# Value products of the second sequence moved behind the next scores, and routing of eight sequences at a time in a loop of four pairs

## The edit

Two things. In TensorE's list the last two value units of sequence 1 move from the end of the step to the next step, behind the scores of its sequence 0; the key projection is cut in two halves around `untranspose`, and the second half of the query projection goes behind `subtract_max`. ScalarE accordingly takes the norm of the pair `s + 2` ahead of the copy of the output of `s - 1`. And the routing takes eight sequences (four pairs) at once, so each of its instructions is issued in every fourth step with twice the elements; the loop's body has four steps in place of two, over the same 48 steps. To make room in SBUF, `band` is kept once and broadcast over the heads, `same_as` has one buffer for both ranks, and `mark` shares memory with `marks`.

```diff
-        with eng.Fori(6, PAIRS // 2 - 2) as i:
-            step(Pair(i, 0))
-            step(Pair(i, 1))
+        with eng.Fori(3, PAIRS // 4 - 1) as i:
+            for c in range(4):
+                step(Pair(i, c))
...
-    def quad(s, lag):
+    def octet(s, lag):
 
         n = s - lag
-        return n if n.par == 1 and n.real else None
-
-    def four(a, n):
-
-        return a[:, bass.ds((n - 1).n * 2, 4)]
+        return n if n.c % 4 == 3 and n.real else None
+
+    def eight(a, n):
+
+        return a[:, bass.ds((n - 3).n * 2, 8)]
...
         def step(s):
+            if (s + 2).real:
+                normed(s + 2)
             if (s - 1).real:
                 copy_out_t(s - 1, 1)
-            if (s + 2).real:
-                normed(s + 2)
...
         def find_first(n):
-            dve.wait_ge(M["exp_done"], n.half + 1)
-            dve.tensor_reduce(four(total, n), four(scaled, n), AX_X, ALU.add).then_inc(M["total_done"], 1)
-            dve.tensor_reduce(four(prob[:, 0], n), four(scaled, n), AX_X, ALU.max).then_inc(M["first_done"], 1)
+            dve.wait_ge(M["exp_done"], n.oct + 1)
+            dve.tensor_reduce(eight(total, n), eight(scaled, n), AX_X, ALU.add).then_inc(M["total_done"], 1)
+            dve.tensor_reduce(eight(prob[:, 0], n), eight(scaled, n), AX_X, ALU.max).then_inc(M["first_done"], 1)
...
-                                     band[near, :, far], start=False, stop=False, skip_group_check=True)
+                                     band[near, far].rearrange("p (o q) -> p o q", o=1).broadcast_to([64, 4, 64]), start=False, stop=False, skip_group_check=True)
...
             if s.real:
                 scores(s, 0)
             if (s - 1).real:
+                values_unit(s - 1, 1, 2)
+                values_unit(s - 1, 1, 3)
+            if (s + 1).real:
+                key_projection(s + 1, 0)
+            if (s - 1).real:
                 untranspose(s - 1, 1)
             if (s + 1).real:
-                key_projection(s + 1)
-                query_projection(s + 1, 0)
+                key_projection(s + 1, 1)
             if s.real:
                 turn_max(s, 0)
             if (s + 1).real:
-                query_projection(s + 1, 1)
+                query_projection(s + 1, 0)
             if (s - 1).real:
                 attention_t(s - 1)
             if s.real:
                 subtract_max(s, 0)
+            if (s + 1).real:
+                query_projection(s + 1, 1)
+            if s.real:
                 values_unit(s, 0, 0)
...
             if s.real:
                 values_unit(s, 1, 1)
-                values_unit(s, 1, 2)
-                values_unit(s, 1, 3)
-            if quad(s, 8):
-                rank(s, quad(s, 8))
+            if octet(s, 8):
+                rank(s, octet(s, 8))
```

More of the change, by code:

```diff
@@ L65, in n @@
     def n(self):
-        return self.i * 2 + self.c
+        return self.i * 4 + self.c
     @property
@@ L73, in half, with oct @@
     def half(self):
-        return self.i + self.c // 2
+        return self.i * 2 + self.c // 2
     @property
     def beyond(self):
-        return self.i * 2 + self.c - PAIRS if isinstance(self.i, int) else None
+        return self.i * 4 + self.c - PAIRS if isinstance(self.i, int) else None
     @property
     def real(self):
-        return not isinstance(self.i, int) or 0 <= self.i * 2 + self.c < PAIRS
+        return not isinstance(self.i, int) or 0 <= self.i * 4 + self.c < PAIRS
     def landed(self):
         return (self.half + 1) * 16
+    @property
+    def oct(self):
+        return self.i + self.c // 4
 def attention_block(nc, ctx, T, D):
@@ L135, in attention_block @@
     tb = sb("tb", [P, DIM])
-    band = sb("band_sb", [P, 4, SEQ], BF16)
+    band = sb("band_sb", [P, SEQ], BF16)
     qmask = sb("qmask_sb", [P, 2])
@@ L176, in attention_block @@
     ones_b = sb("ones_b", [P, P], BF16)
[L177 to L182, removed]
+    peak = sb("peak", [P, 8])
+    same_as = sb("same_as", [P, 8, EXPERTS])
+    rest = sb("rest", [P, 8, EXPERTS])
+    marks = sb("marks", [P, TOPK, 8, EXPERTS], BF16)
+    mark = marks[:, 0]
+    ranked = sb("ranked", [P, TOPK, 8, EXPERTS])
     CH = T["chunks"]
@@ L217, in run @@
             step(Pair(0, c))
-        with eng.Fori(6, PAIRS // 2 - 2) as i:
-            step(Pair(i, 0))
-            step(Pair(i, 1))
+        with eng.Fori(3, PAIRS // 4 - 1) as i:
+            for c in range(4):
+                step(Pair(i, c))
         for c in range(PAIRS - 4, PAIRS + 9):
             step(Pair(0, c))
-    def quad(s, lag):
+    def octet(s, lag):
         n = s - lag
-        return n if n.par == 1 and n.real else None
-    def four(a, n):
-        return a[:, bass.ds((n - 1).n * 2, 4)]
+        return n if n.c % 4 == 3 and n.real else None
+    def eight(a, n):
+        return a[:, bass.ds((n - 3).n * 2, 8)]
     def each(a):
-        return a.rearrange("p (b o) -> p b o", o=1).broadcast_to([P, 4, EXPERTS])
-    every = rev[:].rearrange("p (o e) -> p o e", o=1).broadcast_to([P, 4, EXPERTS])
+        return a.rearrange("p (b o) -> p b o", o=1).broadcast_to([P, 8, EXPERTS])
+    every = rev[:].rearrange("p (o e) -> p o e", o=1).broadcast_to([P, 8, EXPERTS])
     block = ctx.enter_context(nc.Block())
@@ L368, in less_peak @@
         def less_peak(n):
-            pool.wait_ge(M["peak_done"], n.half + 1)
-            pool.tensor_tensor(four(scaled, n), four(logits, n), each(peak[:]), ALU.subtract).then_inc(M["less_done"], 1)
+            pool.wait_ge(M["peak_done"], n.oct + 1)
+            pool.tensor_tensor(eight(scaled, n), eight(logits, n), each(peak[:]), ALU.subtract).then_inc(M["less_done"], 1)
         def code_of(n, k):
             same, done, read = (("same1_done", "code1_done", "expert1_done"), ("same2_done", "code2_done", "expert2_done"))[k]
-            pool.wait_ge(M[same], n.half + 1)
-            wait_for(pool, M[read], n.half)
-            pool.tensor_tensor(same_as[:, k], same_as[:, k], every, ALU.mult).then_inc(M[done], 1)
+            pool.wait_ge(M[same], n.oct + 1)
+            wait_for(pool, M[read], n.oct)
+            pool.tensor_tensor(same_as[:], same_as[:], every, ALU.mult).then_inc(M[done], 1)
         def place_of(n):
-            pool.wait_ge(M["ranked_done"], n.half + 1)
-            pool.tensor_tensor(four(T["place"], n), ranked[:, 0], ranked[:, 1], ALU.add).then_inc(M["place_done"], 1)
+            pool.wait_ge(M["ranked_done"], n.oct + 1)
+            pool.tensor_tensor(eight(T["place"], n), ranked[:, 0], ranked[:, 1], ALU.add).then_inc(M["place_done"], 1)
         def route(s):
[L384 to L391, removed]
+            if octet(s, 3):
+                less_peak(octet(s, 3))
+            if octet(s, 5):
+                code_of(octet(s, 5), 0)
+            if octet(s, 7):
+                code_of(octet(s, 7), 1)
+            if octet(s, 9):
+                place_of(octet(s, 9))
         def step(s):
@@ L514, in exp_logits @@
         def exp_logits(n):
-            act.wait_ge(M["less_done"], n.half + 1)
-            act.activation(four(scaled, n), four(scaled, n), ACT.Exp).then_inc(M["exp_done"], 1)
+            act.wait_ge(M["less_done"], n.oct + 1)
+            act.activation(eight(scaled, n), eight(scaled, n), ACT.Exp).then_inc(M["exp_done"], 1)
         def weight_heads(first, end):
@@ L528, in step @@
         def step(s):
+            if (s + 2).real:
+                normed(s + 2)
             if (s - 1).real:
                 copy_out_t(s - 1, 1)
-            if (s + 2).real:
-                normed(s + 2)
             if (s - 2).real:
                 normed2(s - 2)
-            if quad(s, 4):
-                exp_logits(quad(s, 4))
+            if octet(s, 4):
+                exp_logits(octet(s, 4))
             if s.beyond == -1:
@@ L583, in _ @@
         dve.tensor_copy(before[:], before_f[:]).then_inc(M["setup_dve"], 1)
-        for j in range(4):
-            dve.tensor_copy(band[:, j], band_f[:]).then_inc(M["setup_dve"], 1)
+        dve.tensor_copy(band[:], band_f[:]).then_inc(M["setup_dve"], 1)
         dve.wait_ge(M["w_split"], 2)
@@ L689, in find_peak @@
             dve.wait_ge(M["logits_done"], (n + 1).n)
-            wait_for(dve, M["less_done"], n.half)
+            wait_for(dve, M["less_done"], n.oct)
             dve.sem_inc(M["dve_passed"], 1)
-            dve.tensor_reduce(peak[:], four(logits, n), AX_X, ALU.max).then_inc(M["peak_done"], 1)
+            dve.tensor_reduce(peak[:], eight(logits, n), AX_X, ALU.max).then_inc(M["peak_done"], 1)
         def find_first(n):
-            dve.wait_ge(M["exp_done"], n.half + 1)
-            dve.tensor_reduce(four(total, n), four(scaled, n), AX_X, ALU.add).then_inc(M["total_done"], 1)
@@ L697, in find_first @@
-            dve.tensor_reduce(four(prob[:, 0], n), four(scaled, n), AX_X, ALU.max).then_inc(M["first_done"], 1)
+            dve.wait_ge(M["exp_done"], n.oct + 1)
+            dve.tensor_reduce(eight(total, n), eight(scaled, n), AX_X, ALU.add).then_inc(M["total_done"], 1)
```

(91 more changed lines are left out.)

## What the kernel has to compute

```python
qp = _rope(jnp.einsum('bsd,ed->bse', q, wq))
kp = _rope(jnp.einsum('bsd,ed->bse', k, wk))
vp = jnp.einsum('bsd,ed->bse', v, wv)
...
scores = jnp.where(valid[None, None], scores, neg)
attn = jax.nn.softmax(scores, axis=-1)
out = jnp.einsum('bhnqk,bhnkd->bhnqd', attn, vband)
...
top_k_probs, ei = jax.lax.top_k(pb, K)
flat = ei.swapaxes(0, 1).ravel()
one_hot = jax.nn.one_hot(flat, E, dtype=jnp.int32)
pos = jnp.cumsum(one_hot, axis=0) * one_hot
...
x = x + jnp.tanh(g_xattn[0]) * _L0_xattn_ref(_layernorm(x, axis=-1), ctx_1024, ctx_1024, ...)
x = x + jnp.tanh(g_ffn[0]) * _L0_ffn_ref(_layernorm(x, axis=-1), ...)
```

## The kernel as it stood

| what | before |
|---|---|
| time, median of 3 runs | 1644.4 us |
| time of the profiled execution | 1642.05 us |
| span of the profiled execution | 1640.3 us |
| TensorE busy | 1447.6 us (88%) |
| VectorE busy | 1411.9 us (86%) |
| ScalarE busy | 1178.4 us (72%) |
| GpSimd busy | 974.9 us (59%) |
| 400 to 1000 us: TensorE / VectorE / ScalarE / GpSimd busy | 556.09 / 547.25 / 471.20 / 379.22 us |
| 400 to 1000 us: granted TensorE clock | 1.00 |

### Its profile

The page is one execution under the profiler, slowest core; times in us unless marked ns, Lnnn a source line. Parts: engine busy times, 40 slices in busy tenths (PEclk is TensorE's granted clock), DMA queues, the critical chain, the costliest instruction groups (busy, mean ns, idle before and its releaser), DMA issues. The chain is left out here.

```text
span 1640.3 us, 50836 instructions
## 1 busy us (share of the span) xinstructions
PE 1447.6 (88%) x16928; PEld 1211.1 (74%) x16928; DVE 1411.9 (86%) x3262; ACT 1178.4 (72%) x2289; POOL 974.9 (59%) x1478
## 2 busy tenths in 40 slices
PE   3899999999999999999999999999639999999991
PEld 3677777777777777777777777777429999999990
DVE  3788989999999998999999999998657999999973
ACT  3787877887787787788778778877536777767750
POOL 3665666666666666666666666666211566666666
PEclk9999999999999999999999999999759999999995
DMA  3124422212211211221221121121013899999996
GB/s 103 53 92 143 150 66 83 78 64 66 94 64 64 95 65 64 77 83 64 71 89 64 64 95 65 64 95 42 27 55 127 298 321 319 321 306 317 318 291 217
DMA packets 137543, 210.47 MB, mean 128 GB/s; under 512 B 16624, under 2 KB 69872, under 8 KB 137456
## 3 DMA queue, kind: packets, MB, share of 16 engines
q1 hardware_dynamic: 106736, 142.29, 26.8%
q0 software_dynamic: 12288, 33.57, 6.7%
q10 hardware_dynamic: 18432, 33.56, 5.5%
HBM read 125.47 MB, written 83.89 MB: 128 GB/s over the span
## 5 line engine op out<-in xcount | busy, mean ns | idle before, releaser
L597 DVE TRANSPOSE_TENSOR_REDUCE part_max<-ST 128x16 f32<-128x512 f32 x512 | 320.7, 682 | 22.3 <-PE ST L843 21.7
L425 ACT ACTIVATE probs_t<-ST 128x512 f32<-128x512 f32 x512 | 264.3, 603 | 18.9 <-PE ST L858 15.8
L870 PE MATMUL PO<-probs_t,v_aug 128*32 128x128 f32 x4096 | 166.7, 280 | 50.3 <-ACT probs_t L425 37.7
L1204 POOL DMA_INDIRECT first<-eo_d,code x128 | 125.4, 980 | 131.7 <-DMA eo_d<-eo 80.5
L870 PEld LDWEIGHTS PO<-probs_t,v_aug 128*32 128x32 f32 x4096 | 96.8, 109 | 104.1 <-ACT probs_t L425 78.1
L1327 PE MATMUL GU<-we_hi,s_hi 128*128 128x256 f32 x512 | 155.5, 304 | 0.0
L1204 POOL DMA_INDIRECT second<-eo_d,code x128 | 123.4, 964 | 42.4 <-issue 32.0
L336 POOL TENSOR_TENSOR k_rot<-k_cos,k_sin 128x256 f32<-128x256 f32 x64 | 47.0, 734 | 170.7 <-DVE k_sin L635 170.7
L1328 PE MATMUL GU<-we_hi,s_lo 128*128 128x256 f32 x512 | 145.0, 283 | 0.0
L1329 PE MATMUL GU<-we_lo,s_hi 128*128 128x256 f32 x512 | 145.0, 283 | 0.0
L466 ACT ACTIVATE at_hi<-F 128x512 fp32r<-128x512 f32 x64 | 38.2, 597 | 130.8 <-PE F L890 130.8
(11 more groups left out here) (155 smaller groups left out, 5614.5 us busy)
## 6 DMA issues: line engine op xcount, KB each, us to landing
eo_d<-eo ACTq DMA_DIRECT2D x128, 256.0 KB, 3.9
x_in_sb<-x SPq DMA_DIRECT2D x64, 256.0 KB, 2.8
c_in_sb<-ctx_t SPq DMA_DIRECT2D x64, 256.0 KB, 2.9
xr_sb<-x SPq DMA_DIRECT2D x64, 256.0 KB, 4.1
x_d<-x SPq DMA_DIRECT2D x64, 256.0 KB, 4.1
xn_d<-xn SPq DMA_DIRECT2D x64, 256.0 KB, 4.3
raw<-xn_d SPq DMA_DIRECT2D x64, 256.0 KB, 4.4
xr<-x_d SPq DMA_DIRECT2D x64, 256.0 KB
```

Source lines behind the costliest of these rows:

```text
L425: act.activation(probs_t[:, b, i].rearrange("p j q -> p (j q)"), ST[i][:], ACT.Exp) \
L597: dve.tensor_reduce(part_max[:, i, 0], ST[i][:].rearrange("p (c l) -> p c l", l=32), AX_X, ALU.max, apply_transpose=True).then_inc(M["part ...
L870: last = pe.matmul(PO[32 * j:32 * j + 32, i * SEQ:(i + 1) * SEQ], v_aug[:, n.par, b, head], probs_t[:, b, i, j], start=True, stop=True)
L1204: pool.indirect_dma_start(out=dst[:, n.turn(3)], out_offset=None, in_=D["eo_d"][n.group].rearrange("r e c -> (r e) c"), in_offset=bass.Ind ...
```

## Expected

VectorE was taken to set the loop's pace, with TensorE the limit in light steps. Lighter routing and the new order, less some TensorE waiting, were taken as 0.65 us for each of 62 pairs, 40 us off: 1603 us, range 1588 to 1626.

## Timing with the edit

The kernel now needs 5.3% more time.

The changed kernel takes 1731.5 us (median of 8 runs, 1726.11 to 1734.82) against 1644.9 us before in the same comparison (8 runs): a ratio of 1.0526, 95% interval 1.051 to 1.0542. The forecast was 1603 us. The profiled execution has a span of 1727.8 us, 87.5 us more than before.

A forecast was written before the change was run, and what follows sets the result against it.

The forecast's parts named there:

- VectorE sets the pace, and routing of eight sequences takes 0.7 us for each pair off it: Loop, VectorE's routing: stretches cost about 4.2 us for four pairs instead of 7.1, 44 us over some 62 pairs.
- TensorE becomes the limit in the light steps; 0.65 us of each pair arrives: Loop steps with little routing: TensorE limits there, so 0.65 us for each of 62 pairs arrives, 40 us.
- The floor of 16.7 us for a pair: Early pairs, little routing: 48 maxima in 100 us, about the old order's floor, 0.9 us below the loop.
- close behind: Loop: TensorE, 556.09 us by modelled ends, was said to follow VectorE, the pace-setter, busy for 547.25 of 600 us.
- The new order fills the wait for the first exponential: TensorE's row: half a query projection fills this wait, 25.4 us over 33 pairs, 0.77 each.
- The strongest way to end slower: TensorE's row: delayed value products add some 0.8 us wait per pair; net 0.3 us more, 1663 us; chance of slower 0.06.
- the loop's body was not priced: Loop of four steps: the prediction has no term for its body's length or for loading its instructions.

## Review

### Why the prediction was wrong

The forecast was 40 us faster, 1603 us; the kernel became 87 us slower. The main cause is the one thing of the change that the forecast priced at nothing: the loop of four pairs in place of two. TensorE's body grew from 931 to 1848 instructions. It no longer stays loaded: the instruction queue moved 155 packets in place of 41, and at each of the eleven returns to the loop's top TensorE stands still until the first instructions have come in anew: eleven waits of 7.5 to 9.0 us, 88.3 us together, which end with no other engine. With only TensorE's steps written out, and all else as in the change, the kernel took 1614.8 us in place of 1731.5; that is 116.8 us for TensorE's loop. With the longer loop alone put into the kernel before, it took 1698.9 us in place of 1642.3. With the change's body cut to 1464 instructions, by leaving out the mask and two of three products of the scores, the waits were gone and the queue moved 37 packets.

The forecast's steps one by one:

- **VectorE sets the pace, and routing of eight sequences takes 0.7 us for each pair off it.** Right. Summed over the routing's groups from 400 to 1000 us, VectorE spent about 70 us for 34 pairs before, 2.1 us for each, and about 45 us for 34.5 pairs with TensorE written out, 1.3 us: 0.8 us less. A reduction of 64 elements took 207 ns and one of 128 took 277. The rows agree with what the Trainium skill says in "Perfetto Trace Analysis", section "DVE / Act Engine Instruction": a fixed cost for each instruction weighs most where operands are small.
- **TensorE becomes the limit in the light steps; 0.65 us of each pair arrives.** The mechanism was right, the size was not. By the starts of the maxima twelve pairs of the loop took 213.7 us before (603.76 to 817.47), 17.8 us each, and 208.7 us with TensorE written out (407.51 to 616.20), 17.4 us each; the gain of the whole is 27.6 us, not 40. TensorE is then busy for 584.54 of 600 us, and VectorE waits 22.9 us for its scores. The floor of 16.7 us for a pair was read from 48 maxima in 100 us. They come in bursts of four, so that such a count is good to about four, 15.4 to 18.2 us. By the starts of the maxima the early pairs before the change (the fifth to the twelfth) took 17.7 us each, hardly less than in the loop, so the floor of 16.7 was a misreading. Nor was TensorE "close behind" VectorE, as the forecast had it: by its modelled ends it was the busier of the two before, with 556.09 of 600 us against 547.25, and so had little room for a faster pace.
- **The new order fills the wait for the first exponential.** Right. That wait, 25.4 us between 400 and 1000 us, is gone in the change. The order alone gained 10.7 us; with the routing of eight it added 20.5 us, as only then had VectorE room.
- **The strongest way to end slower: the delayed products put a new wait into each pair, 1663 us.** It didn't happen: the order alone gave 1631.7 us, without a wait above 0.6 us ahead of the scores. The true way was not among those named.
- **The step that failed: the loop's body was not priced.** The forecast took the 48 steps to run as before, whatever the length of the body. The page before had the row from which to ask: 41 packets on the instruction queue for the whole execution, so that its loop of two steps was loaded once. The change doubles TensorE's static code in the loop, and nothing in the forecast asked whether the double still stays.

The cost has two parts of like size. A body that is too long costs about 60 us: 57 us with the long loop alone, and 62.6 us between the change with 20 idle transposes ahead of its loop (1677.3) and the change with TensorE written out (1614.8). The waits are then 3.5 and 3.8 us, about 40 us together, and the rest fits the clock: with the transposes, 48 us of TensorE's work behind the eleven waits ran at the 1.2 GHz level, which by an estimate (half the time of that work) costs 24 us. The other part, 54.2 us, hangs on where the loop happens to stand in the program. In the change two instruction packets come one after the other before the first score; with the 20 idle transposes ahead of the loop only one does, and the waits fall from 8.0 to 3.8 us. Only this one shift was tried, and what about the place matters, the loop's top or its end, stays open. The parts are differences of four measured times, so that they add up to 1731.5 by themselves; the kernel before took 1644.9, 1642.3 and 1642.8 us in the three comparisons that they come from, so each part is good to some 2 to 3 us.

On loading, the Trainium skill, "Runtime: NRT & Kernel Launch", section "Instruction fetch mechanics", says that instructions come in blocks of 16 KiB and that a taken branch to a target no longer held forces a load before work can go on. This case agrees: 155 packets moved 2.54 MB, 16.4 KB each, and the waits stand at the branch back to the top and not at the first pass. The same section of the Trainium skill speaks of a window of two blocks of 256 for such a branch. That isn't borne out for TensorE: bodies of 931 and 1464 instructions looped without being loaded again, and the measurement decides. That section of the Trainium skill also gives TensorE room for 2048 instructions, which is eight such blocks. This case doesn't speak against it: by an estimate from that figure, with blocks counted from the start of the program, the body of 1848 instructions begins 203 instructions into a block and touches nine blocks, one more than there is room for, and that of 1464 touches seven. The runs alone say that the border lies between 1464 and 1848.

Not tried: the kernel before with TensorE written out. So the 27.6 us hold whatever writing out itself gives or takes in a kernel whose loop stayed loaded.

### What to carry to other kernels

Count the instructions of each engine in a loop's body before lengthening it; a period forced by one small part (here the routing's four pairs) lengthens the body of the busiest engine too. Look at the packets of the instruction queue: if there are far more of them after a loop is lengthened, as here 155 in place of 41, the body may no longer stay loaded, and an engine that runs all the time can be written out instead, as here for 1614.8 us. And take a pace from the start times of a long row of like instructions, not from a count in a short window.

### What the runs showed of the hardware

- TensorE's loop was loaded anew at each pass with a body of 1848 or 1855 instructions (155 and 144 packets on the instruction queue) and not with 931 or 1464 (41 and 37). At a return to the top it stood still for 3.2 to 4.1 us where one instruction packet came before the first score, and for 7.5 to 9.0 us where two did. The first pass, reached from straight code, had no such wait.
- Straight code was loaded without such waits: with 48 steps written out, TensorE was busy for 584.54 of 600 us at a granted clock of 1.00, though 121 instruction packets came in over the whole execution.
- A shift of 40 instructions ahead of a loop that doesn't stay loaded moved the time by 54.2 us, 3.1%, with the loop itself unchanged.
- Around each standstill of 7.5 to 9.0 us the granted clock fell to 0.50, and 3.6 to 6.5 us of the work after it ran at that level; with standstills of 3.5 to 4.1 us it was 3.4 to 5.1 us of work, and in three of the eleven cases the clock fell only after the work had begun again.
